# Queries and keys of the first attention kept in SBUF and copied there to each pair's rows

## The edit

- x's first quad is loaded, then the queries', keys' and values' part of the weights (3/4 of them), then the other quads, then the rest of the weights, which is split into its parts at the end of the block. The weights' stage lies in the tile `Y`.
- Turning a quad's columns to high and low parts comes one stage earlier in ScalarE's and VectorE's order; TensorE turns the next quad after the first two query and key tiles of this one.
- High and low parts of queries and keys are written to SBUF and stay there: group 0 in the tiles of the feed-forward weights, group 1 over the normalised columns `xH` and `xL`, for which ScalarE waits until all four tiles of the quad are projected. `split_qk` and its stores are gone.
- The first pair's 48 rows are copied from there quad by quad (48 copies of 16 rows by 512), each quad once group 0 of it is split. The second pair is copied at the start of `narrow_attention`, the later ones where they were loaded before. TensorE waits for the first pair by quad.
- The feed-forward weights are prepared in another order (the down weights first), and GpSimd waits for the copies of pair 3 before it writes over group 0.

```diff
@@ -116,11 +116,12 @@
 
         eng.wait_ge(self.low, C * groups)
 
-    def sync(self, sp):
+    def sync(self, sp, aside):
         for g in range(NQ):
             sp.dma_start(self.group(self.X, g), self.group(self.x, g)).then_inc(self.loads[g], 16)
-
-    def vector(self, dve, aside):
+            aside(g)
+
+    def vector(self, dve, ahead, behind):
...
@@ -154,11 +155,12 @@
                 scales(s - 1)
             if s < NQ:
                 stats(s)
-            if 0 <= s - 2 < NQ:
-                lows(s - 2)
-            aside(s)
-
-    def scalar(self, act, aside):
+            ahead(s)
+            if 0 <= s - 1 < NQ:
+                lows(s - 1)
+            behind(s)
+
+    def scalar(self, act, ahead, behind):
         def roots(g):
             act.wait_ge(self.var, g + 1)
...
-
-    def __init__(self, nc, ctx, sides_ctx, split):
+    def __init__(self, nc, ctx, sides_ctx, sh, ffn):
         sb = lambda n, s, d: ctx.enter_context(nc.sbuf_tensor(n, s, d))
         side = lambda n: sides_ctx.enter_context(nc.sbuf_tensor(n, [P, 2, T], F32R, side="right"))
-        self.split = split
         self.wH, self.wL = (sb(n, [P, C, 4 * D], F32R) for n in ("projectH", "projectL"))
         self.keys, self.queries = side("keys"), side("queries")
-        self.s_store = [ctx.enter_context(nc.semaphore(f"store{i}")) for i in range(self.STAGES)]
+
+        self.tiles = [[t.rearrange("p (w t) -> p w t", w=2) for t in (ffn.flat["guH"], ffn.flat["guL"])],
+                      [sh.xH, sh.xL]]
+        self.s_first = [ctx.enter_context(nc.semaphore(f"first{q}")) for q in range(NQ)]
...
-    def load(self, sp, p):
-        slot, done = p % 2, self.s_ops[p % 2]
+    def load(self, sp, p, quad=None):
+
+        slot, done = p % 2, self.s_ops[p % 2] if quad is None else self.s_first[quad]
+        cols = slice(0, T) if quad is None else slice(quad * TQ, (quad + 1) * TQ)
         for h in range(2):
-            mine = slice((2 * p + h) * self.HD, (2 * p + h + 1) * self.HD)
-            for r, part in enumerate((0, 1, 0)):
-                at = h * self.SIDE + r * self.HD
-                sp.dma_start(self.keys[at:at + self.HD, slot, :].bitcast(F32),
-                             self.split[part, 1, mine, :]).then_inc(done, 16)
-            for r, part in enumerate((0, 0, 1)):
-                at = h * self.SIDE + r * self.HD
-                sp.dma_start(self.queries[at:at + self.HD, slot, :].bitcast(F32),
-                             self.split[part, 0, mine, :]).then_inc(done, 16)
-
-    def stored(self, eng, e):
-
-        eng.wait_ge(self.s_store[e % self.STAGES], 32 * (e // self.STAGES + 1))
-
-    def loaded(self, eng, p):
-        eng.wait_ge(self.s_ops[p % 2], self.LOADED * (p // 2 + 1))
+            head = 2 * p + h
+            tiles = self.tiles[head * self.HD // P]
+            mine = slice(head * self.HD % P, head * self.HD % P + self.HD)
+            for which, to, parts in ((1, self.keys, (0, 1, 0)), (0, self.queries, (0, 0, 1))):
+                for r, part in enumerate(parts):
+                    at = h * self.SIDE + r * self.HD
+                    sp.dma_start(to[at:at + self.HD, slot, cols].bitcast(F32),
+                                 tiles[part][mine, which, cols].bitcast(F32)).then_inc(done, 16)
+
+    def loaded(self, eng, p, quad=None):
+
+        if p:
+            eng.wait_ge(self.s_ops[p % 2], self.LOADED * (p // 2 + p % 2))
+        else:
+            eng.wait_ge(self.s_first[quad], self.LOADED)
 
...
+        wS = sh.Y[:, 0:NB // 2, :].rearrange("p b d -> p (b d)").rearrange("p (c o) -> p c o", c=C)
...
-        work = [("J", n) for n in range(2)] + [("V", n) for n in range(ROWS)] + [("J", n) for n in range(2, PER)]
+        qkv, rest = slice(0, 3 * D), slice(3 * D, 4 * D)
+
+        work = [("V", n) for n in range(ROWS)] + [("J", n) for n in range(EARLY, PER)]
...
-                norm.sync(sp)
-                sp.dma_start(wS[:], weights).then_inc(s_load, 16)
+                def between(g):
+                    if g == 0:
+                        sp.dma_start(wS[:, :, qkv], weights[:, :, qkv]).then_inc(s_load, 16)
+
+                norm.sync(sp, between)
+                sp.dma_start(wS[:, :, rest], weights[:, :, rest]).then_inc(s_late, 16)
+                sp.wait_ge(s_clear, 2)
                 for q in range(NQ):
-                    for n, (group, which) in enumerate(TILES):
-                        e = q * PER + n
-                        sp.wait_ge(s_low, e + 1)
-                        for x in range(2):
-                            sp.dma_start(ops.split[x, which, group * P:(group + 1) * P, q * TQ:(q + 1) * TQ],
-                                         stage[:, e % STAGES, x, :].bitcast(F32)).then_inc(ops.s_store[e % STAGES], 16)
-                        if q == NQ - 1 and group == 0 and which == 1:
-
-                            for last in range(e - STAGES + 1, e + 1):
-                                ops.stored(sp, last)
-                            sp.wait_ge(s_clear, 2)
-                            ops.load(sp, 0)
-                            ops.load(sp, 1)
+                    sp.wait_ge(s_low, q * PER + EARLY)
+                    ops.load(sp, 0, q)
...
+                norm.turn(pe, 0)
+                pe.wait_ge(s_wl, 1)
+                for q in range(NQ):
                     norm.columns_ready(pe, q + 1)
+                    for n in range(EARLY):
+                        tile(q, n)
+                    if q + 1 < NQ:
+                        norm.turn(pe, q + 1)
                     for kind, n in work:
...
+                        (tile if kind == "J" else values)(q, n)
...
+            def tile_of(q, n, part):
+
+                group, which = TILES[n]
+                return ops.tiles[group][part][:, which, q * TQ:(q + 1) * TQ]
...
                 def take(q):
-                    for kind, n in work:
+                    for kind, n in [("J", n) for n in range(EARLY)] + work:
                         if kind == "J":
                             e = q * PER + n
-                            act.wait_ge(s_tile, e + 1)
-                            if e >= STAGES:
-                                ops.stored(act, e - STAGES)
-                            act.activation(stage[:, e % STAGES, 0, :], J[:, e % JRING, :], ACT.Copy,
+
+                            act.wait_ge(s_tile, (q + 1) * PER if TILES[n][0] else e + 1)
+                            act.activation(tile_of(q, n, 0), J[:, e % JRING, :], ACT.Copy,
                                            scale=1.0 if TILES[n][1] else ops.HD ** -0.5).then_inc(s_high, 1)
                         else:
                             e = q * ROWS + n
                             act.wait_ge(s_rows, e + 1)
                             act.copy(V[:, 2 * e:2 * e + 2, :], R[:, e % VRING]).then_inc(s_out, 1)
 
-                def step(s):
+                def ahead(s):
                     if s == 1:
                         act.wait_ge(s_load, 16)
-                        act.copy(ops.wH[:], wS[:]).then_inc(s_wh, 1)
-                    if s >= 3:
-                        take(s - 3)
-
-                norm.scalar(act, step)
-                for q in range(norm.STAGES - 3, NQ):
-                    take(q)
+                        act.copy(ops.wH[:, :, qkv], wS[:, :, qkv]).then_inc(s_wh, 1)
+
+                def behind(s):
+                    if s >= 2:
+                        take(s - 2)
+
+                norm.scalar(act, ahead, behind)
+                act.wait_ge(s_late, 16)
+                act.copy(ops.wH[:, :, rest], wS[:, :, rest]).then_inc(s_wh, 1)
 
             @block.vector
             def _(dve):
@@ -374,20 +376,23 @@
                     for n in range(PER):
                         e = q * PER + n
                         dve.wait_ge(s_high, e + 1)
-                        dve.scalar_tensor_tensor(stage[:, e % STAGES, 1, :], J[:, e % JRING, :],
-                                                 1.0 if TILES[n][1] else ops.HD ** -0.5, stage[:, e % STAGES, 0, :],
+                        dve.scalar_tensor_tensor(tile_of(q, n, 1), J[:, e % JRING, :],
+                                                 1.0 if TILES[n][1] else ops.HD ** -0.5, tile_of(q, n, 0),
                                                  ALU.mult, ALU.subtract).then_inc(s_low, 1)
 
-                def step(s):
+                def ahead(s):
                     if s == 1:
                         dve.wait_ge(s_wh, 1)
-                        dve.tensor_tensor(ops.wL[:], wS[:], ops.wH[:], ALU.subtract).then_inc(s_wl, 1)
-                    if s >= 3:
-                        take(s - 3)
-
-                norm.vector(dve, step)
-                for q in range(norm.STAGES - 3, NQ):
-                    take(q)
+                        dve.tensor_tensor(ops.wL[:, :, qkv], wS[:, :, qkv], ops.wH[:, :, qkv], ALU.subtract)\
+                            .then_inc(s_wl, 1)
+
+                def behind(s):
+                    if s >= 2:
```

(88 more changed lines are left out.)

## The program it belongs to

```python
def attention_0(x, w_project, w_out):          # x is the layer's norm of the input
    qkv = einsum("bsd,od->bso", x, w_project)  # w_project: 768 x 256
    q, k, v = split into 3 and 16 heads of 16
    att = einsum("bhqd,bhkd->bhqk", q, k) / sqrt(16)
    att = where(causal, -1e9, att)
    out = einsum("bhqk,bhkd->bhqd", softmax(att), v)
    return einsum("bsd,od->bso", out, w_out)

def reference(x, ...):
    x = x + layernorm(attention_0(layernorm(x)))
    x = x + layernorm(ffn_0(layernorm(x)))          # 256 -> 1024 -> 256, silu
    x = x + layernorm(attention_1(layernorm(x)))    # 16 heads of 128
    return x + layernorm(experts_1(layernorm(x)))   # 64 experts, 8 of them per row
```

## Where the time went without the edit

| | |
|---|---|
| time, median of 3 runs | 1301.92 us |
| the profiled execution's own time | 1296.59 us |
| its span on the slowest core (core 7) | 1294.9 us |
| spans of all 8 cores | 1283.0 to 1294.9 us |
| TensorE, matmuls busy | 1109.2 us (86%) |
| VectorE busy | 781.4 us (60%) |
| ScalarE busy | 644.7 us (50%) |
| GpSimd busy | 304.7 us (24%) |
| mean granted TensorE clock, core 7 | 0.923 |

### Profiler output for the unedited kernel

One profiled execution on the slowest core, in us unless ns is written; L12 is line 12 of the kernel. 1 busy time (PEld: TensorE's weight loads), 2 busy tenths in 40 slices (PEclk: granted clock), 3 DMA queues, 4 the chain that ended last, 5 costly groups with the idle time before them and its releaser, 6 DMA issues. The chain is left out here.

```text
span 1294.9 us, 20985 instructions; the slowest of 8 cores (1283.0 to 1294.9 us)
## 1 busy us (share of the span) xinstructions
PE 1109.2 (86%) x7528; PEld 796.7 (62%) x7528; DVE 781.4 (60%) x1711; ACT 644.7 (50%) x1030; POOL 304.7 (24%) x397
## 2 busy tenths in 40 slices
PE   2936999999999999896899995799999999983886
PEld 2823444344444444333788885588888888873875
DVE  4345658878887878853345644655555555533886
ACT  4401456666666666674445542435444444434544
POOL 2010002221212211213202313522322223002663
PEclk9955669999999999998899998799999999986999
DMA  3890003041330403002000001101101110004910
GB/s 97 215 129 15 1 18 50 18 59 26 42 54 15 58 18 51 2 2 70 1 1 2 1 1 52 39 1 33 34 1 33 34 34 1 17 1 175 301 65 9
DMA packets 30322, 57.51 MB, mean 44 GB/s; under 512 B 4811, under 2 KB 20621, under 8 KB 27789
## 3 DMA queue, kind: packets, MB, share of 16 engines
q1 hardware_dynamic: 30221, 56.16, 19.0%
HBM read 47.17 MB, written 8.72 MB: 43 GB/s over the span
## 5 line engine op out<-in xcount | busy, mean ns | idle before, releaser
L701 DVE TENSOR_REDUCE x_own<-n_M 128x1 f32<-128x512 f32 (+3 forms) x640 | 348.2, 601 | 63.2 <-PE n_M L590 55.9
L590 PE MATMUL n_M<-keys,queries 48*128 48x512 f32 (+2 forms) x640 | 246.9, 465 | 54.3 <-DVE x_own L701 26.4
L615 PE MATMUL n_S<-queries,keys 50*128 50x512 f32 (+2 forms) x640 | 236.6, 455 | 11.4 <-DMA queries<-oL 9.2
L590 PEld LDWEIGHTS n_M<-keys,queries 48*128 48x128 f32 x640 | 117.9, 201 | 197.5 <-DVE x_own L701 140.6
L671 ACT ACTIVATE N<-n_S 128x1024 f32<-128x1024 f32 (+3 forms) x160 | 141.3, 898 | 77.2 <-PE n_S L615 75.4
L671 ACT ACTIVATE X<-n_S 128x1024 f32<-128x1024 f32 (+3 forms) x160 | 140.7, 900 | 73.9 <-PE n_S L615 72.0
L615 PEld LDWEIGHTS n_S<-queries,keys 50*128 50x128 f32 x640 | 109.0, 194 | 24.1 <-DMA queries<-oL 10.0
L1475 ACT CAST w_ptH<-w_TR 128x512 fp32r<-128x512 f32 x80 | 46.8, 585 | 105.9 <-PE w_TR L1382 105.9
L1399 PE MATMUL w_O<-w_rowsH,w_ptH 128*128 128x256 f32 x320 | 96.1, 300 | 3.6 <-DVE w_ptL L1582 2.9
L1329 PE MATMUL w_S<-xH,w_reach 128*128 128x512 f32 x256 | 89.6, 402 | 1.4 <-DVE w_reach L1534 1.4
L1399 PE MATMUL w_O<-w_rowsH,w_ptL 128*128 128x256 f32 x320 | 90.2, 282 | 0.0
(11 more groups left out here) (278 smaller groups left out, 2613.8 us busy)
## 6 DMA issues: line engine op xcount, KB each, us to landing
split_qk<-f_stage SPq DMA_DIRECT2D x32, 256.0 KB, 5.0
e_wS<-in_expert_weights SPq DMA_DIRECT2D x4, 1920.0 KB, 21.1
keys<-split_qk SPq DMA_DIRECT2D x48, 128.0 KB, 6.7
queries<-split_qk SPq DMA_DIRECT2D x48, 128.0 KB, 7.5
X<-in_L_attn_x SPq DMA_DIRECT2D x8, 512.0 KB, 7.6
e_wS<-in_expert_weights SPq DMA_DIRECT2D x2, 1536.0 KB, 10.6
e_gate<-gates SPq DMA_DIRECT2D x4, 704.0 KB, 17.7
queries<-oL SPq DMA_DIRECT2D x128, 2.0 KB
```

Of the source, the lines that this page charges most:

```text
L590: m = pe.matmul(out[:, 0:max(width, 2 * P)], ops.side(queries, h)[:, p % 2, i * P:(i + 1) * P], ops.side(keys, h)[:, p % 2, c * TQ:c * TQ ...
L615: m = pe.matmul(S[:, n % 2, h, at:TQ], ops.side(keys, h, 2)[:, p % 2, j * P:(j + 1) * P], ops.side(queries, h, 2)[:, p % 2, qi * TQ + at:( ...
L701: dve.tensor_reduce(pieces[:, k % 2, h, i % BQ, c:c + 1], src[:, 0:width], AX.X, ALU.max)\
```

## On the chip

The kernel now needs 1.2% less time.

The changed kernel takes 1279.82 us (median of 4 runs, 1278.75 to 1294.1), beside 1300.09 us for the kernel before (4 runs). The ratio is 0.9882, with a 95% interval of 0.9838 to 0.9927, that is 9 to 21 us less.

A forecast was written before the change was run, and what follows sets the result against it. The prediction took the projections and the way of queries and keys to their rows, both ahead of the attention, as the path that sets the end. 1301.9 - 18.8 - 3 (clock) gave 1280 us, range 1264 to 1290.

The forecast's parts named there:

- the stretch between 67.21 and 82.01: From last projected tile's split to the attention block's opening: 14.8 us go, by copying quad by quad and moving second-pair loads.
- The gain of 7 us at the first projection matmul: Start of TensorE's projections: weights loaded second bring the first one from 27.10 to about 20.
- the sum's term of about 3 us against the change: Late split of group 1 and remaining weights at the block's end, plus short TensorE stalls during the next norm: 3 us lost.
- 18.8 was forecast: Path ahead of the attention: 7 and 14.8 us gained, about 3 lost, masks staying, make 18.8 us.
- The 3 us that the prediction put on a shorter stretch at half speed: Clock: TensorE's gap ahead of the attention shrinks from about 20 to 7 us, perhaps shortening half speed; 3 us, up to 20.
- The slower case that the prediction set against its sum: Attention pairs: slow 16-partition copies delay row-maximum transfers, some 4 us stall in each of 7 pairs, 1308; slower 0.02.

## Looking back

### Why the prediction was right, and where its sum was not

The main cause of the measured 9 to 21 us is the way of queries and keys to the first pair's rows. In the kernel before it held the stretch from the last split tile, at 67.21 us, to the opening of the attention's block, at 82.01: SyncE waits 6.2 us for stores to land in DRAM, until 68.85, issues the 24 loads of the first two pairs until 79.77, and then the last four stores until 81.64. The landing of the loads stands close behind. What SyncE's queue waited for from 28 to 90 us (us in total, times, longest), and its timeline, on core 7 before:

```profile
SPq L257 <- DMA split_qk<-f_stage: 6.2, 1, 6.2
```

```profile
68.85 1.25 SPq L248 DMA_DIRECT2D keys<-split_qk  x3
...
78.43 1.34 SPq L252 DMA_DIRECT2D queries<-split_qk  x3
79.81 1.83 SPq L293 DMA_DIRECT2D split_qk<-f_stage  x4
```

With the DRAM route kept and the weights loaded early, the first row-maximum matmul came at 83.6 us, against 86.2 before and 69.2 in the changed kernel; with the SBUF route kept and the weights loaded late it came at 71.9. These are medians of the cores. So the route, with the copies' new schedule, carries 14.3 to 14.4 us of the 17.0 and the early weights 2.6 to 2.7; the two add up.

- That the stretch between 67.21 and 82.01 would go was right. What in it counts came out of three runs. In the kernel before, taking 12 of the 24 load issues out of it alone opened the block 5.4 us earlier but moved the first row maximum by only 1.7 us, because the first pair's data then had not landed. With the weights early, loading the first pair by quads, but through DRAM, made the kernel 0.5% slower than before, with 21.3 us of waits for stores on SyncE of one core. In the changed kernel, copying the whole first pair at the end, but in SBUF, gave 74.4. So 9.2 us (83.6 - 74.4) come from SBUF in the place of DRAM together with the second pair's later issue, and 5.2 us (74.4 - 69.2) from the quads on top; through DRAM the quads cost time. How much of the DRAM route's price comes from all 8 cores using it at once was not tried.
- The copies in SBUF landed sooner than the loads: one of 128 KB took a median of 4.6 us for keys, where the load of 128 KB from DRAM took 6.7. A copy of 32 KB took 2.0 us, and a store of 256 KB to DRAM 5.0. The Trainium skill, "DMA: Bandwidth & Descriptors", section "Latency and other measured facts", has the receipt round trip to the target memory as the main part of a DMA's fixed cost and HBM as the slowest target. The trace goes the same way at the one size that both routes share, 4.6 against 6.7 us, but both of these write to SBUF, and no run here separates the receipt from the rest.
- The gain of 7 us at the first projection matmul was right in size: 8.48 us on the slowest cores of the two profiles, 7.2 in the medians of the cores. Most of it was lost again before the block's end. The early weights are the smaller part of it: with the rest of the change kept and the weights loaded late, the first projection matmul still came at 21.3 us in the median, beside 19.0 with them and 26.2 before, but the last one at 63.1, beside 61.0 and 63.3. So the 5 us that the rest of the change gained at the start were all lost by the projections' end.
- The step that failed is the sum's term of about 3 us against the change, put down to the late splits at the block's end and to short stalls of TensorE. It was 6.6 us: from the first projection matmul to the last took 42.17 us instead of 38.37, with two waits of 1.33 us for ScalarE's norm of the next quad, and with nine matmuls at the start (five in the kernel before) that began 0.43 us after the one ahead of them, where later ones began 0.23 us after; and from the last projection matmul to the block's opening, without the way through DRAM, took 4.55 us instead of 1.74 to the last split, for the late split of group 1, the rest of the weights and, last of all, SyncE's issue of the 48 copies until 64.82. So 8.48 + 14.80 - 6.61 = 16.67 us, where 18.8 was forecast.
- The 3 us that the prediction put on a shorter stretch at half speed also failed: they were 0. TensorE's gap ahead of the attention did shrink, from 19.76 to 7.77 us, but from the first row maximum to the end the slowest cores took 1209.65 us in the changed kernel and 1209.28 before. With matmuls of zeros in what was left of the gap the granted clock fell at about 76 us instead of 64, but it fell, and the median core's span was 1270.5 us beside 1271.3. So the gap is not where this time can be won; what takes the clock in the ramp stays open.
- The slower case that the prediction set against its sum, copies out of 16 partitions that take twice as long as loads from DRAM and hold up the row-maximum transfers, did not come: the copies land sooner. TensorE's waits for row-maximum transfers in front of the score matmuls were 8.9 us in all on the slowest core, and 9.2 before.

That the forecast of 1280 us stood so near 1279.82 owes something to chance: the two terms missed in the same direction, 5 us together. With 16.7 and 0 in their place the sum would have given 1285.2, and 0.9882 of 1300.09 is 1284.8.

### What to carry to other kernels

Where a stage ends with a round trip through DRAM, look for the three things in series, the stores' landing, the loads' issue and the loads' landing; taking away one can uncover the next, as it did here, where half of the issue gave 1.7 us and the whole route 14.4. Where the source is already in SBUF, copy in pieces as they come, and count the issue of each piece: the queue that issues them can be what ends the block. Where the slowest of several cores sets the time and the cores scatter, read the moment that the change moves and the median core, as the time alone could not tell the changed kernel from one without its early weights.

### What the runs showed of the hardware that was not expected

- How long TensorE stays at half speed differs between cores of one execution, and goes with which core is the slowest. In the changed kernel with matmuls of zeros in TensorE's gap, core 5 had its first row maximum at 70.0 us, was back at a clock of 0.98 between 130 and 140, and ended at 1265.6 us; core 6 began at 70.5, was still at 0.50 between 160 and 170, and ended at 1282.3. These are the fastest and the slowest core of that execution, with mean clocks of 0.948 and 0.929, the highest and the lowest. That is 16.7 us, as much as the change itself.
- A copy from SBUF to SBUF of 16 rows cost SyncE 0.57 us to issue, a load from DRAM 0.42 us. Where the first pair was copied whole, the issue rose to 1.26 to 1.31 us for most copies from the fourth on, while 24 loads of the same 128 KB from DRAM were issued in a row at about 0.45 us each. So what lands sooner can cost more at the issue.
- In the changed kernel the projection matmuls from 19.18 to 23.02 us ran 0.43 us apart and the later ones 0.23, both in stretches in which the record has the granted clock at 1.00. The Trainium skill, "TensorE: Matmul & The Clock Gate", Part 1, has 1.2 GHz for the cold array and 2.4 GHz for the warm one. The two distances, nearly a factor of 2 apart, fit these, and the record does not show this first change.
